# Expert rows packed into 71 tiles of 256 instead of 40 blocks of 512, with weights per tile and two tiles' products interleaved

### What is the reference?

```python
capacity = max(4, int(1.25 * N * 2 / E))                  # 2560
top_logits, top_idx = jax.lax.top_k(xf @ w_g.T, 2)
router_probs = jax.nn.softmax(top_logits, axis=-1)
oh = jax.nn.one_hot(top_idx, E, dtype=jnp.int32)
oh_t = oh.transpose(1, 0, 2).reshape(2 * N, E)
pos = jnp.cumsum(oh_t, axis=0).reshape(2, N, E).transpose(1, 0, 2)
rank = jnp.sum((pos - 1) * oh, axis=-1)                   # row inside the expert
valid = rank < capacity
buf = jnp.zeros((E, capacity, C)).at[top_idx, clip(rank)].add(xf[:, None, :] * valid[..., None])
h = jnp.square(jax.nn.relu(jnp.einsum('ecd,edf->ecf', buf, c_fc)))
expert_out = jnp.einsum('ecf,efd->ecd', h, c_proj)
out = jnp.sum(expert_out[top_idx, clip(rank)] * (router_probs * valid)[..., None], axis=1)
```

### What does the change do?

The rows of an expert are no longer padded to 2560. VectorE computes each expert's number of 256-row tiles and its first tile, and a table `expert_of` that names the expert of each of 71 tiles, which is the most that 16384 rows can need. A row's place is its expert's first row plus its rank. `experts_mlp` walks over 71 tiles of 256 rows. SyncE reads the tile's expert from the table and loads both weight matrices for every tile, into two alternating buffers each; on the host they are laid out so that a partition's part is contiguous. TensorE widens tile n+1 and turns tile n+2 before it narrows tile n. Relu and square take two of the 256-column products at once, so they still handle 512 columns.

```diff
 EXPERTS, TOPK, FF = 8, 2, 1024
 FT = FF // P
 CAP = max(4, int(1.25 * NTOK * TOPK / EXPERTS))
-SLOTS = EXPERTS * CAP
+MB = 256
+NBLK = (NTOK * TOPK + EXPERTS * (MB - 1)) // MB
+SLOTS = NBLK * MB
 BLK = 512
 PRIM, RANK, SEL = 64, 64, 32
...
 MAGIC = 12582912.0
-def route(nc, logits, slot_token, get_at, weight, logits1, a1, b1, logits2, a2, b2, w1_out, w2_out):
+def route(nc, logits, slot_token, expert_of, get_at, weight, logits1, a1, b1, logits2, a2, b2, w1_out, w2_out):
     TE = NT * EXPERTS
     KT = SEL * RANK // P
...
         num = sb("num", [P, 2, NT])
         tmp = sb("tmp", [P, NT, EXPERTS])
         oh = [sb(f"oh{k}", [P, NT, EXPERTS]) for k in range(2)]
-        total = sb("total", [P, EXPERTS, NT])
+        total = [sb(f"prior{k}", [P, EXPERTS, NT]) for k in range(2)]
         upto = sb("upto", [P, EXPERTS, NT])
         count1 = sb("count1", [P, EXPERTS])
+        rows_of, tiles_of, first_tile, first_row = (sb(n, [P, EXPERTS]) for n in ("rows_of", "tiles_of", "first_tile", "first_row"))
+        block_col, block_of = sb("block_col", [P, NBLK]), sb("block_of", [P, NBLK])
+        base = sb("base", [P, NT])
         rank = sb("rank", [P, NT])
         ok = sb("ok", [P, NT])
         place = sb("place", [P, NT])
...
                                              fill=0.0, base=0, pattern=[[0, EXPERTS], [1, NT]], channel_multiplier=0))
                 link(nc.gpsimd.iota(hi_col[:], pattern=[[1, P]], base=0, channel_multiplier=0, allow_small_or_imprecise_dtypes=True))
                 link(nc.gpsimd.iota(lo_col[:], pattern=[[1, SLOT_TILES]], base=0, channel_multiplier=0, allow_small_or_imprecise_dtypes=True))
-                link(nc.gpsimd.memset(slot_token[:, SLOT_TILES:], 0))
+                link(nc.gpsimd.iota(block_col[:], pattern=[[1, NBLK]], base=0, channel_multiplier=0, allow_small_or_imprecise_dtypes=True))
             @block.scalar
             def _(act):
...
                 link(ts(den[:], e2[:], 1.0, None, ALU.add))
                 link(v.reciprocal(weight[:, 0, :], den[:]))
                 link(tt(weight[:, 1, :], e2[:], weight[:, 0, :], ALU.mult))
+                flat = lambda x: x.rearrange("p e t -> p (e t)")
+                dve.wait_ge(counted, 2)
                 for k in range(2):
-                    dve.wait_ge(counted, k + 1)
...
+                    link(v.tensor_copy(total[k][:], p_total[k][:].rearrange("p (t e) -> p e t", e=EXPERTS)))
+                    link(v.tensor_tensor_scan(flat(upto[:]), flat(nottile0[:]), flat(total[k][:]), 0.0, ALU.mult, ALU.add))
+                    link(tt(total[k][:], upto[:], total[k][:], ALU.subtract))
                     if k == 0:
                         link(v.tensor_copy(count1[:], upto[:, :, NT - 1]))
                     else:
-                        link(tt(total[:], total[:], count1[:].unsqueeze(2).broadcast_to([P, EXPERTS, NT]), ALU.add))
-                    link(tt(tmp[:], p_before[k][:].rearrange("p (t e) -> p t e", e=EXPERTS), total[:].rearrange("p e t -> p t e"), ALU.add))
+                        link(tt(total[k][:], total[k][:], count1[:].unsqueeze(2).broadcast_to([P, EXPERTS, NT]), ALU.add))
+                        link(tt(rows_of[:], count1[:], upto[:, :, NT - 1], ALU.add))
+
+                link(ts(rows_of[:], rows_of[:], float(CAP), None, ALU.min))
+                link(ts(tiles_of[:], rows_of[:], 1.0 / MB, (MB - 1.0) / (2 * MB), ALU.mult, ALU.add))
+                link(ts(tiles_of[:], tiles_of[:], MAGIC, None, ALU.add))
+                link(ts(tiles_of[:], tiles_of[:], -MAGIC, None, ALU.add))
+                link(v.tensor_tensor_scan(first_tile[:], ones[:, 0:EXPERTS], tiles_of[:], 0.0, ALU.mult, ALU.add))
+                link(tt(first_tile[:], first_tile[:], tiles_of[:], ALU.subtract))
+                link(ts(first_row[:], first_tile[:], float(MB), None, ALU.mult))
+                link(ts(block_of[:], block_col[:], first_tile[:, 1:2], None, ALU.is_ge))
+                for e in range(2, EXPERTS):
+                    link(v.scalar_tensor_tensor(block_of[:], block_col[:], first_tile[:, e:e + 1], block_of[:], ALU.is_ge, ALU.add))
+                link(v.tensor_copy(expert_of[:], block_of[:]))
+                for k in range(2):
+                    link(tt(tmp[:], oh[k][:], first_row[:].unsqueeze(1).broadcast_to([P, NT, EXPERTS]), ALU.mult))
+                    link(v.tensor_reduce(base[:], tmp[:], AX_X, ALU.add))
+                    link(tt(tmp[:], p_before[k][:].rearrange("p (t e) -> p t e", e=EXPERTS), total[k][:].rearrange("p e t -> p t e"), ALU.add))
                     link(tt(tmp[:], tmp[:], oh[k][:], ALU.mult))
                     link(v.tensor_reduce(rank[:], tmp[:], AX_X, ALU.add))
                     link(ts(ok[:], rank[:], float(CAP), None, ALU.is_lt))
                     link(tt(weight[:, k, :], weight[:, k, :], ok[:], ALU.mult))
-                    link(ts(place[:], rank[:], float(CAP - 1), None, ALU.min))
-                    link(v.scalar_tensor_tensor(place[:], num[:, k, :], float(CAP), place[:], ALU.mult, ALU.add))
+                    link(v.scalar_tensor_tensor(place[:], rank[:], float(CAP - 1), base[:], ALU.min, ALU.add))
                     link(v.tensor_copy(get_at[:, k, :], place[:]))
                     link(ts(lo[:], place[:], 1.0 / P, -(P - 1.0) / (2 * P), ALU.mult, ALU.add))
...
                 dve.wait_ge(table_set, 1)
-def experts_mlp(nc, x_rows, slot_token, w_in, w_out, out_rows):
-
-    RT = BLK // P
-    blocks = CAP // BLK
-    n_blocks = EXPERTS * blocks
+def experts_mlp(nc, x_rows, slot_token, expert_of, w_in, w_out, out_rows):
+
+    RT = MB // P
+    J = FT // 2
     with ExitStack() as ctx:
         sb, ps, sem = opener(nc, ctx, "moe")
+        two = lambda name, shape: [sb(f"{name}{i}", shape) for i in range(2)]
         ident = sb("ident", [P, P])
-        win = sb("win", [P, DT, FF])
-        wout = sb("wout", [P, FT, D])
+        win, wout = two("win", [P, DT, FF]), two("wout", [P, FT, D])
         ix = sb("ix", [P, RT], U32)
         xin = [sb(f"xin{t}", [P, D]) for t in range(RT)]
-        xT = sb("xT", [P, DT, BLK])
-        hT = sb("hT", [P, FT, BLK])
-        rel = sb("rel", [P, 4, BLK])
+        xT = sb("xT", [P, DT, MB])
+        hT = two("hT", [P, FT, MB])
+        rel = sb("rel", [P, J, 2, MB])
         osb = sb("osb", [P, RT, D])
-        fc_ps = [ps(f"fc{n}", [P, BLK]) for n in range(4)]
-        tp_ps = [ps(f"tp{n}", [P, BLK]) for n in range(DT)]
-        o_ps = [ps(f"o{n}", [P, 2, D]) for n in range(RT // 2)]
-        id0, id1 = sem("id_zeroed"), sem("id_made")
-        win_in, wout_in, x_in, ix_ready, settled = (sem(n) for n in ("win_in", "wout_in", "x_in", "ix_ready", "settled"))
+        fc_ps = [ps(f"fc{j}", [P, 2, MB]) for j in range(J)]
+        tp_ps = ps("tp", [P, DT, MB])
+        o_ps = [ps(f"o{u}", [P, RT, D]) for u in range(2)]
+        id0 = sem("id_zeroed")
+        win_in, wout_in = ([sem(f"{n}{u}") for u in range(2)] for n in ("win_in", "wout_in"))
+        x_in, ix_ready, settled, id1 = (sem(n) for n in ("x_in", "ix_ready", "settled", "id_made"))
         x_turned, xT_ready, fc_done, relu_done, h_ready = (sem(n) for n in ("x_turned", "xT_ready", "fc_done", "relu_done", "h_ready"))
         o_done, o_ready, o_stored, osb_free = sem("o_done"), sem("o_ready"), sem("o_stored"), sem("osb_free")
+
+        def loop(eng, step):
+
+            step(0, 0, 0)
+            step(1, 1, 0)
+            with eng.Fori(0, (NBLK - 5) // 2) as i:
+                for u in range(2):
+                    step(i * 2 + 2 + u, u, i + 1)
+            for n in range((NBLK - 5) // 2 * 2 + 2, NBLK):
+                step(n, n % 2, n // 2, n + 1 < NBLK, n + 2 < NBLK, n + 3 < NBLK)
         with nc.Block() as block:
             @block.sync
             def _(sp):
-                with sp.Fori(0, EXPERTS) as e:
...
+                def weights(n, u, first=False):
+                    e = sp.value_load(expert_of[0:1, bass.ds(n, 1)], min_val=0, max_val=EXPERTS - 1)
+                    if not first:
+                        sp.wait_ge(fc_done, (n - 1) * J)
+                    sp.dma_start(win[u][:].rearrange("p t f -> p (t f)"), w_in[bass.ds(e * P, P), :]).then_inc(win_in[u], 16)
+                    if not first:
+                        sp.wait_ge(o_done, n - 1)
+                    sp.dma_start(wout[u][:].rearrange("p t d -> p (t d)"), w_out[bass.ds(e * P, P), :]).then_inc(wout_in[u], 16)
+
+                weights(0, 0, True)
+                weights(1, 1, True)
+
+                def step(n, u, h, one=True, second=True, third=True):
+                    if second:
+                        weights(n + 2, u)
+                loop(sp, step)
             @block.gpsimd
             def _(pool):
...
                 gather(0)
                 identity_tile(nc, pool, ident, id0, id1)
                 pool.nop().then_inc(osb_free, 1)
-                pool.wait_ge(x_turned, 1)
...
+                for n in (1, 2):
+                    pool.wait_ge(x_turned, n)
```

(106 more changed lines are left out.)

### What did one profiled run look like?

One profiled execution on the slowest core, in us unless ns is written; L12 is line 12 of the kernel. 1 busy time (PEld: TensorE's weight loads), 2 busy tenths in 40 slices (PEclk: granted clock), 3 DMA queues, 4 the chain that ended last, 5 costly groups with the idle time before them and its releaser, 6 DMA issues. The chain is left out here.

```text
span 4938.8 us, 70557 instructions
## 1 busy us (share of the span) xinstructions
PE 4218.7 (85%) x23232; PEld 3043.2 (62%) x23232; DVE 2490.5 (50%) x5484; ACT 2016.4 (41%) x4116; POOL 1055.1 (21%) x1655
## 2 busy tenths in 40 slices
PE   5878786989999999994788888888888888868998
PEld 3555554566666666662566766666666666655666
DVE  7888885522222222224566666666666666531111
ACT  5655652111122111222455555555555555432222
POOL 0111112011111111113333333333333332210000
PEclk8989897999999999996788888889888898889999
DMA  1101010421111111112111111111111110002111
GB/s 32 40 26 39 26 35 23 133 93 53 46 43 51 55 51 55 51 34 69 43 35 39 30 37 39 39 39 36 38 40 39 40 39 22 18 16 77 55 52 50
DMA packets 211808, 219.60 MB, mean 44 GB/s; under 512 B 97860, under 2 KB 177476, under 8 KB 211524
## 3 DMA queue, kind: packets, MB, share of 16 engines
q1 hardware_dynamic: 186452, 139.56, 9.6%
q0 software_dynamic: 25088, 76.83, 5.4%
HBM read 146.85 MB, written 69.99 MB: 44 GB/s over the span
## 5 line engine op out<-in xcount | busy, mean ns | idle before, releaser
L483 PE MATMUL moe_o<-moe_wout,moe_hT 128*128 128x256 f32 x2560 | 563.0, 381 | 24.7 <-DVE moe_hT L511 24.7
L500 ACT ACTIVATE moe_rel<-moe_fc 128x512 f32<-128x512 f32 x320 | 191.1, 597 | 917.6 <-PE moe_fc L472 917.6
L472 PE MATMUL moe_fc<-moe_xT,moe_win 128*128 128x512 f32 x1280 | 558.1, 594 | 2.9 <-DMA moe_win<-in_moe_w 2.9
L483 PEld LDWEIGHTS moe_o<-moe_wout,moe_hT 128*128 128x128 f32 x2560 | 483.1, 190 | 98.1 <-issue 34.0
L472 PEld LDWEIGHTS moe_fc<-moe_xT,moe_win 128*128 128x128 f32 x1280 | 243.9, 191 | 293.6 <-issue 291.4
L511 DVE TENSOR_TENSOR moe_hT<-moe_rel 128x512 f32<-128x512 f32 x320 | 221.3, 692 | 353.2 <-ACT moe_rel L500 353.2
L515 DVE COPY moe_osb<-moe_o 128x512 f32<-128x512 f32 x80 | 51.5, 685 | 573.2 <-PE moe_o L483 573.2
L1723 DVE SCALAR_TENSOR_TENSOR gdr_y<-gdr_bank,gdr_cw,gdr_y 128x511 f32<-128x511 f32 (+2 forms) x384 | 287.3, 748 | 68.1 <-ACT gdr_y L1987 45.1
L2184 PE MATMUL gdr_bank<-gdr_hT,gdr_wqkv 128*128 128x512 f32 x512 | 285.2, 685 | 21.0 <-ACT gdr_qk L2002 15.9
L2303 PE MATMUL gdr_bank<-gdr_ident,gdr_T 128*128 128x128 f32 x768 | 133.8, 303 | 109.7 <-DMA gdr_T<-blocks_in 57.4
L635 PE MATMUL ffn_fc<-ffn_xT,ffn_win 128*128 128x512 f32 x512 | 224.0, 596 | 2.4 <-DMA ffn_win<-ffn_w 2.4
(11 more groups left out here) (383 smaller groups left out, 8585.5 us busy)
## 6 DMA issues: line engine op xcount, KB each, us to landing
slots_out<-moe_osb POOLq DMA_DIRECT2D x40, 512.0 KB, 3.4
ffn_xin<-mixed_rows SPq DMA_DIRECT2D x17, 512.0 KB
gla_xp<-in_xT_rows SPq DMA_DIRECT2D x16, 512.0 KB, 4.6
gla_xres<-in_x_rows SPq DMA_DIRECT2D x16, 512.0 KB, 4.0
token_rows<-gla_x POOLq DMA_DIRECT2D x16, 512.0 KB, 3.4
rt_W<-in_fc_b SPq DMA_DIRECT2D x32, 256.0 KB, 3.4
rt_W<-in_fc_aT SPq DMA_DIRECT2D x32, 256.0 KB, 3.3
moe_win<-in_moe_w SPq DMA_DIRECT2D x8, 1024.0 KB
```

The source lines that it names most:

```text
L472: ins = nc.tensor.matmul(fc_ps[m % 4][:], win[:, c, m * P:(m + 1) * P], xT[:, c, :], start=(c == 0), stop=(c == DT - 1))
L483: ins = nc.tensor.matmul(o_ps[t // 2][:, t % 2, :], hT[:, k, t * P:(t + 1) * P], wout[:, k, :], start=(k == 0), stop=(k == FT - 1))
L500: nc.scalar.activation(rel[:, m % 4, :], fc_ps[m % 4][:], ACT.Relu).then_inc(relu_done, 1)
```

### What were the times without the change?

| | before |
|---|---|
| median of the timed runs | 4936.81 us |
| profiled execution's own time | 4940.41 us |
| its span | 4938.8 us |
| TensorE busy, whole span | 4218.7 us (85%) |
| VectorE busy | 2490.5 us (50%) |
| ScalarE busy | 2016.4 us (41%) |
| GpSimd busy | 1055.1 us (21%) |
| DMA, whole span | 219.60 MB, mean 44 GB/s |
| first widening record of the experts' stage | 1059.5 us |
| last narrowing record of it | 2233.6 us |

### What happened to the run time?

Faster: a run takes 3.0% less time than it did.

The changed kernel takes 4793.46 us (median of 9 runs, 4779.37 to 4803.85), against 4939.96 us for the kernel before (10 runs). The ratio is 0.9701, with a 95% interval from 0.9683 to 0.9719: 146.5 us less, and inside the predicted range.

What follows compares the result with a forecast made beforehand. The prediction took TensorE to bound the experts' stage, where the change acts; -127 - 25 + 20 = -132 us gave about 4805 us, and a little kept back for unseen gaps made 4810 us, range 4785 to 4855.

Steps and rivals of the forecast that it cites:

- Less TensorE work: Experts' stage: 71 tiles of 256 rows instead of 40 blocks of 512 cut TensorE's work from 1164.5 to 1038 us, by 127.
- Interleaving removes the wait: Experts' stage: widening the next tile before narrowing the present one removes the 24.7 us wait for the last squared tile.
- Weights per tile are hidden: Experts' stage: a pair of weight loads lands in about 11 us, within one tile's time of about 14.6 us.
- the way to slower: Experts' stage: a weight pair takes 18 us, making the stage about 1280 us and the kernel 5040 us; slower 0.04.
- The allowance of 20 us: Added time: 5 us for routing's small VectorE steps, 15 us for loop turns, unrolled ends and stray waits.
- 5 us more kept back: Whole kernel: a little kept back for unseen gaps, moving the forecast from about 4805 to 4810 us.

### Why was the prediction right?

**The main cause.** The experts' stage is TensorE's work, and it shrank from 1174.1 to 1014.1 us because fewer rows are multiplied and because the next tile's products fill the wait for relu and square. The runs split the two. With the 71 packed tiles padded back to 80 and nothing else changed, the stage took 1142.5 us: packing is worth 128.4 us at this tile size. With the old order of widening and narrowing and 71 tiles, it took 1107.3 us: interleaving is worth 93.2 us. With both put back it took 1247.1 us, 73 us more than the 40 blocks of 512 before the change. So the 160 us are -128 for packing, -105 for interleaving (the size it has with 80 tiles), and +73 for cutting the blocks in two. Taken in the other order, the same runs give -140 for packing and -93 for interleaving. Of the 73 us, 60 are idle time of TensorE before narrowing products, nearly all of it waits for the last square (24.7 us before, 84.8 us with 80 small tiles in the old order), and 13 are busy time of TensorE. No run packs rows in blocks of 512; by the same formula that gives 71 tiles, 39 such blocks would be needed instead of 40, so the small tiles are what lets packing save work.

**Less TensorE work: right.** The prediction took 127 us off TensorE, from a cost of 0.220 us per record of 256 columns and a count of 4544 records (two to a product). The nine tiles that packing leaves out measured 128.4 us. Its absolute costs were a little high, since the busy times of neighbouring groups overlap: it had 14.6 us per tile and the stage shows 14.28 us. The error stood on both sides of the difference and cost little. That a product of 256 columns still hides its weight load of 190 ns was read off the narrowing products of before, and it held: TensorE was busy for all of the 200 us from 1400 to 1600 us, at a granted clock of 1.00 of full speed.

**Interleaving removes the wait: right, at the net size.** The prediction took off the 24.7 us that the kernel before spent waiting for the last squared tile. That wait is zero after the change. With the same rows as before, 80 tiles, the stage fell from 1174.1 to 1142.5 us: TensorE's idle time went from 24.8 to 0.8 us and its busy time from 1149.4 to 1141.7 us. What the prediction did not say is that small tiles without interleaving would have cost 1.31 us more each, 93 us in all with 71 of them. Interleaving is therefore not the smaller part of the change: with 71 packed tiles in the old order the kernel took 4887.21 us and kept little more than a third of the gain, and with padding and the old order it took 5048.03 us, 2% slower than before.

**Weights per tile are hidden: right.** With weights loaded for two tiles only, the stage took 1014.2 us against 1014.1 us. A pair of loads was all in place 9.1 us after its first issue, where 14.28 us were to be had; the way to slower, a pair that takes 18 us, was far off.

**The allowance of 20 us: wrong in both terms, and with a term missing.** The prediction set aside 5 us for the routing steps that were added and 15 us for loop turns and stray waits in the experts' stage. Routing took 183.5 us, before 186.0; with 80 tiles it took 186.3 us, so the added steps cost about 0.3 us and a shorter table of places gave more than that back. In the stage all recurring idle time is gone: TensorE was busy for 1013.3 of 1014.1 us. What the prediction put at nothing is the delta rule, the stage behind, whose instructions the change does not touch: it took 15 us more, 2248.8 us against 2233.7 us in the profiles. By medians, all that is not the experts' stage took 3766 us before and 3779 us after, 13 us more, with an uncertainty of about 9 us.

Why it grew is open. The traces show one wait that grew by nearly as much, while others rose and fell by less: TensorE's for the loads of `gdr_T` from `blocks_in`, 57.4 us before, 71.0 us after, and 71.0 to 77.2 us in all seven kernels with small tiles, padded or packed. So the packed places of the rows are not the cause, and no run shows what is.

An effect of another kind was found in the experiments. One tile added to the 80 leaves three tiles written out behind the loop instead of four and moves the code of all later stages; the kernel took 4938.96 us, where 4946.15 us plus 14 us for the tile were due. One tile added to the 71 does the reverse, and the kernel took 4826.14 us, where 4793.46 us plus 14 us were due. So the same later stages cost some 20 us more with an even count of tiles than with an odd one, and that the place of their code is the cause is inferred from this, since no run moved the code alone. About 12 us of the 20 are visible at one line of the delta rule's loop, as five waits of TensorE, up to 2.8 us each, in which it waited for nothing that the profile shows; its weight loads show 12.5 us more of such waits there.

On this the Trainium skill, in "Runtime: NRT & Kernel Launch", section "Instruction fetch mechanics", says that instructions come in blocks of 16 KiB, read in sequence, and that a taken branch to a block that is not at hand stalls the engine for a fetch. The traces agree in so far as the five waits lie spread over the loop and are there with 72 and 80 tiles and not with 71 and 81, and one of the two instruction queues moved 98 packets and 1.61 MB in the delta rule after the change, 16 KB each, the other 98 packets of 8 KB. That the waits are fetches is not shown, nor on which engine the rest of the 20 us arises: all engines' code moved together.

**The sum.** From 4936.8 us, -127 - 25 + 20 gave 4805 us, and 5 us more kept back made 4810 us. The profiles show -160.0 us in the experts' stage (the prediction's terms for it come to -137), -2.5 in routing, +15.1 in the delta rule and +0.8 elsewhere. The direction, the mechanism and the size held; 4793.46 us is 17 us under the forecast, because the stage gained 23 us and routing 7.5 us more than allowed for, and the delta rule's 15 us, which the prediction did not have, took back a part; the 5 us kept back and a median before that came out 3 us higher make up the rest.

### What carries over to other kernels?

Where an engine is busy all the time, price a change by its count of instructions times their share of the busy time, read from a group of the same shape, and check it against the length of the stage, since the busy times of groups overlap. Cutting tiles in two to waste fewer rows doubles the handovers: at the same number of rows it lost 73 us of this stage when the next tile's work was not put ahead of the wait, and gained 32 us when it was. Packing alone paid for that loss here (1107.3 us in the old order, 1174.1 us before), but kept less than half of the stage's gain. When a kernel is long, compare stage by stage and not by the total: here the total of an experiment missed by 24 us for a reason that lay in stages that nobody had touched. And compare medians there and not one profile with one other: the delta rule with the same later code took 2283.0 us in one profile and 2261.8 us in another, at mean granted clocks of 0.84 and 0.85.

### What did the runs show of the hardware that was not expected?

- The same later stages cost about 20 us more with an even count of tiles ahead of them than with an odd one, which puts their code in another place: all but the experts' stage took 3798 to 3804 us in three kernels and 3773 to 3783 us in four.
- Leaving out some 145 MB of weight loads, 37 instead of 184 GB/s, changed TensorE's stage by 0.1 us.
- A single tile written out or looped has no visible cost of its own: 1014.1, 1028.3, 1142.5 and 1156.4 us for 71, 72, 80 and 81 tiles are 14.28 us each.
